# Local attention: each query and key column projected once, halves exchanged by DMA

### What does this kernel compute?

```python
h = shift_token(x)
qkv = h @ wqkv                       # 128 -> 3 * 512, 8 heads of 64
q, k, v = (to_heads(t) for t in split(qkv, 3))
q = l2norm(q) * qs
k = l2norm(k) * ksc
# rotary_xpos; rotate_half(x) = concat([-x2, x1]) of the two halves of 32
q = q * cos * scale + rotate_half(q) * sin * scale
k = k * cos / scale + rotate_half(k) * sin / scale
o = local_attention(q, k, v)         # windows of 64, each sees itself and the one before
x = x + o @ wo
```

### What was edited?

Queries and keys are projected once, into one bank each, four banks in turn. One VectorE instruction per projection multiplies the bank by both tables, after ScalarE has squared it. The sine table now goes with the plain rows. When the two projections of a batch have been multiplied, the SyncE queue issues four DMAs of 32 partitions each, which carry the product with the sine table to the other half of its head in a second SBUF buffer; GpSimd waits for all four and adds. Product buffers hold two batches of two projections, `crossed` likewise. The split weights shrink from five to three pieces per layer. Layout of tables and weights on the host follows.

```diff
@@ -869,7 +869,7 @@
 WARM_PRODUCTS = 2
-SPLIT_BESIDE = range(4, 4 + 2 * 10, 2)
+SPLIT_BESIDE = range(4, 4 + 2 * 6, 2)
 def phase_experts(c, d):
@@ -1489,11 +1489,11 @@
 Q_COLS = 32
-L_SPLIT = 5 * INNER
+L_SPLIT = 3 * INNER
 HX_SCALE = 2.0 ** 4
 QKV_SCALE = WEIGHT_SCALE * HX_SCALE
 L_PIECES = L_SPLIT // T
-L_COLS = 4 * INNER + INNER + NT * P + 2 * HID + 3 * P + 13
+L_COLS = L_SPLIT + NT * P + 2 * HID + 3 * P + 13
 class LocalWeights:
@@ -1520,9 +1520,9 @@
     def load(self, sp, d):
         sp.dma_start(self.all[:], d["l_weights"][self.l]).then_inc(self.here, 16)
-    def columns(self, q, half, at, n):
-
-        at += INNER * q + 2 * INNER * half
+    def columns(self, q, at, n):
+
+        at += INNER * q
         return self.parts[:, :, at:at + n]
     def high(self, act, n, first):
@@ -1569,7 +1569,7 @@
 PROJECTIONS = ((0, 0), (0, 1), (1, 0), (1, 1), (0, 2), (0, 3), (1, 2), (1, 3))
-TH = 3
+BATCHES = len(PROJECTIONS) // 2
 UNIT_ORDER = tuple((j, hg) for hg in range(2) for j in range(NT))
@@ -1594,7 +1594,8 @@
         scaled = halves_of(h2)
         sq_q, sq_k = ([ph.sb(f"l_sq_{n}{k}", [P, T]) for k in range(count)] for n, count in (("q", NT), ("k", 2)))
         rinv, ssm, tsum = ([ph.sb(f"l_{n}{k}", [P, T]) for k in range(2)] for n in ("rinv", "ss_k", "k_sum"))
-        th = [ph.sb(f"l_halves{k}", [P, 2, T]) for k in range(TH)]
+        products = [ph.sb(f"l_halves{k}", [P, 2, 2, T]) for k in range(2)]
+        crossed = [ph.sb(f"l_crossed{k}", [P, 2, T]) for k in range(2)]
         ssq, rq_rows = ph.sb("l_ss_q", [P, T]), ph.sb("l_rq_rows", [P, T])
         rq = ph.sb("l_rq", [P, NT * LH])
         probs, ptb = [ph.sb(f"l_probs{k}", [P, 4, KW]) for k in range(2)], [ph.sb(f"l_probs_own{k}", [P, 4 * P]) for k in range(2)]
@@ -1622,6 +1623,7 @@
             "weighed", "o_copied", "projected_out", "attended", "ny_low", "ny_high", "scaled", "shifts", "biases"))
         up, gelu, gated, down, fed, first_kept, carried, out_ready = (ph.sem(f"p5_{n}") for n in (
             "up", "gelu", "gated", "down", "fed", "first_kept", "carried", "out"))
+        cross = [ph.sem(f"p5_cross{b}") for b in range(BATCHES)]
         stored = c.stored
         def window(u):
@@ -1638,6 +1640,16 @@
         with nc.Block() as block:
             @block.sync
             def _(sp):
+                def exchange_halves(l, b):
+
+                    sp.wait_ge(halves, 2 * NT * l + 2 * b + 2)
+                    for at in range(0, P, LD // 2):
+                        to = at ^ (LD // 2)
+                        sp.dma_start(crossed[b % 2][to:to + LD // 2], products[b % 2][at:at + LD // 2, :, 1]).then_inc(cross[b], 16)
+
+                for l in range(DEPTH):
+                    for b in range(BATCHES):
+                        exchange_halves(l, b)
                 for p in range(2):
                     sp.wait_ge(out_ready, p + 1)
                     sp.dma_start(out[:, H * p:H * p + H], resid[p]).then_inc(stored, 16)
@@ -1659,10 +1671,11 @@
                     def add_halves(i):
                         q, mm = PROJECTIONS[i]
                         pool.wait_ge(halves, 2 * NT * l + i + 1)
+                        pool.wait_ge(cross[i // 2], 64 * (l + 1))
                         if q and mm >= 2:
                             pool.wait_ge(k_done, NT * l + mm - 1)
-                        nc.gpsimd.tensor_tensor(tsum[mm % 2][:] if q else qf[:, mm], th[i % TH][:, 0], th[i % TH][:, 1],
+                        nc.gpsimd.tensor_tensor(tsum[mm % 2][:] if q else qf[:, mm], products[i // 2 % 2][:, i % 2, 0], crossed[i // 2 % 2][:, i % 2],
                                                 ALU.add).then_inc(k_summed if q else q_summed, 1)
                     def normalise_keys(mm):
@@ -1701,10 +1714,9 @@
                     def project(i, parts=range(3)):
                         q, mm = PROJECTIONS[i]
-                        if i >= 2:
-                            pe.wait_ge(halves, 2 * NT * l + i - 1)
-                        for half in range(2):
-                            last = multiply(bank[2 * (i % 2) + half], w.columns(q, half, P * mm, P), hx_parts, parts)
+                        if i >= 4:
+                            pe.wait_ge(halves, 2 * NT * l + i - 3)
+                        last = multiply(bank[i % 4], w.columns(q, P * mm, P), hx_parts, parts)
                         if 2 in parts:
                             last.then_inc(projected, 1)
@@ -1730,7 +1742,7 @@
                     def values(j):
                         if j >= 2:
                             pe.wait_ge(v_copied, NT * l + j - 1)
-                        multiply(v_bank[j % 2], hx_parts[:, :, P * j:P * j + P], w.parts[:, :, 4 * INNER:]).then_inc(v_ready, 1)
+                        multiply(v_bank[j % 2], hx_parts[:, :, P * j:P * j + P], w.parts[:, :, 2 * INNER:]).then_inc(v_ready, 1)
                     def scores(u):
                         j, hg = UNIT_ORDER[u]
@@ -1739,7 +1751,7 @@
                         pe.wait_ge(q_summed, NT * l + 2 * hg + 2)
                         pe.wait_ge(k_done, NT * l + 2 * hg + 2)
                         if u < 2:
-                            pe.wait_ge(halves, 2 * NT * l + 2 * NT - 1 + u)
+                            pe.wait_ge(halves, 2 * NT * l + 2 * NT - 2 + 2 * u)
                         else:
                             pe.wait_ge(exped, 2 * (UNITS * l + u - 2) + 2)
                         for e in range(2):
@@ -1892,7 +1904,7 @@
                         act.wait_ge(projected, 2 * NT * l + i + 1)
                         if q and mm >= 2:
                             act.wait_ge(k_ss, NT * l + mm - 1)
-                        nc.scalar.activation((sq_k[mm % 2] if q else sq_q[mm])[:], bank[2 * (i % 2)], ACT.Square).then_inc(squared, 1)
+                        nc.scalar.activation((sq_k[mm % 2] if q else sq_q[mm])[:], bank[i % 4], ACT.Square).then_inc(squared, 1)
                     def key_inverse(mm):
                         act.wait_ge(k_ss_read, NT * l + mm + 1)
@@ -1979,16 +1991,15 @@
                     def turn_halves(i):
                         q = PROJECTIONS[i][0]
-                        dve.wait_ge(projected, 2 * NT * l + i + 1)
-                        if i >= TH:
-                            before, mm = PROJECTIONS[i - TH]
+                        if i >= 4:
+                            before, mm = PROJECTIONS[i - 4]
                             if before:
                                 dve.wait_ge(k_summed, NT * l + mm + 1)
                             else:
                                 dve.wait_ge(q_summed, NT * l + mm + 1)
-                        nc.vector.tensor_tensor(th[i % TH][:, 1], bank[2 * (i % 2) + 1], w.tab[:, 2 * q + 1], ALU.mult)
                         dve.wait_ge(squared, 2 * NT * l + i + 1)
-                        nc.vector.tensor_tensor(th[i % TH][:, 0], bank[2 * (i % 2)], w.tab[:, 2 * q], ALU.mult).then_inc(halves, 1)
+                        nc.vector.tensor_tensor(products[i // 2 % 2][:, i % 2], bank[i % 4].unsqueeze(1).to_broadcast([P, 2, T]),
+                                                w.tab[:, 2 * q:2 * q + 2], ALU.mult).then_inc(halves, 1)
                     def read_key_norm(mm):
                         dve.wait_ge(k_ss, NT * l + mm + 1)
@@ -2192,7 +2203,6 @@
                                       gain, shift, row_bias], axis=1)
     w = i["L1_ffn_wqkv"]
-    halves = lambda a: a.reshape(DEPTH, -1, LH, 2, LD // 2)[:, :, :, ::-1].reshape(DEPTH, -1, INNER)
     w_o = i["L1_ffn_wo"].reshape(DEPTH, NT, P, P).transpose(0, 2, 1, 3).reshape(DEPTH, P, NT * P)
     w2 = np.zeros((DEPTH, 3 * P, P), np.float32)
     w2[:, 0:HID] = i["L1_ffn_w2"]
@@ -2200,16 +2210,14 @@
     vec = np.zeros((DEPTH, P, 13), np.float32)
     for k, g in enumerate((i["L1_ffn_q_scale"], i["L1_ffn_k_scale"])):
-        vec[:, :, 2 * k] = np.tile(g, (1, 2))
-        vec[:, :, 2 * k + 1] = np.tile(np.roll(g, LD // 2, axis=1), (1, 2))
+        vec[:, :, 2 * k] = vec[:, :, 2 * k + 1] = np.tile(g, (1, 2))
     vec[:, :, 4] = i["L1_ffn_ln_g"]
     vec[:, :, 5] = i["L1_ffn_ln_b"]
     for ch, (at, rows) in enumerate(HC):
         vec[:, 0:rows, 6 + ch] = i["L1_ffn_b1"][:, at:at + rows]
         vec[:, 0:rows, 9 + ch] = i["L1_ffn_b1"][:, HID + at:HID + at + rows]
     vec[:, :, 12] = i["L1_ffn_b2"]
-    d["l_weights"] = np.concatenate([w[:, :, 0:2 * INNER], halves(w[:, :, 0:INNER]), halves(w[:, :, INNER:2 * INNER]), w[:, :, 2 * INNER:],
-                                     w_o, i["L1_ffn_w1"], w2, vec], axis=2)
+    d["l_weights"] = np.concatenate([w, w_o, i["L1_ffn_w1"], w2, vec], axis=2)
     half = np.arange(0, LD, 2, dtype=np.float32)
     freq = (1.0 / 10000.0 ** (half / np.float32(LD))).astype(np.float32).astype(np.float64)
     t = np.arange(T, dtype=np.float64)
@@ -2220,7 +2228,7 @@
     tables = np.zeros((P, 4, T), np.float32)
     for k, f in enumerate((scale, 1.0 / scale)):
         tables[:, 2 * k] = np.tile(cos * f, (4, 1))
```

(2 more changed lines are left out.)

### Where does the old version spend its time?

How to read it: one execution, slowest core, us unless ns; L and a number is a source line. 1 busy time by engine, 2 the same in 40 slices (tenths; PEclk the granted TensorE clock), 3 DMA queues, 4 the chain that set the end, 5 groups by cost and what they waited for, 6 DMA issues and landing times. The chain is left out here.

```text
span 464.2 us, 5571 instructions; the slowest of 8 cores (458.6 to 464.2 us)
## 1 busy us (share of the span) xinstructions
PE 398.2 (86%) x1930; PEld 173.8 (37%) x1930; DVE 275.0 (59%) x521; ACT 248.2 (53%) x523; POOL 168.7 (36%) x158
## 2 busy tenths in 40 slices
PE   4957998999999898699988768969989987989985
PEld 2612322332232232334422325633456632445652
DVE  0486446755675655457884498737656326765522
ACT  2742254554365447468874456324886252696443
POOL 2354039019205200008879073106564002754310
PEclk9967799999999999989999975599999988999999
DMA  8970000000000000491000000000000000000000
GB/s 212 335 216 2 0 1 1 0 1 0 0 1 1 2 0 1 145 324 79 0 1 1 0 0 0 1 0 1 2 1 0 1 0 0 2 1 1 1 0 23
DMA packets 3315, 15.78 MB, mean 34 GB/s; under 512 B 628, under 2 KB 1652, under 8 KB 2296
## 3 DMA queue, kind: packets, MB, share of 16 engines
q1 hardware_dynamic: 3288, 15.44, 10.8%
HBM read 15.17 MB, written 0.26 MB: 33 GB/s over the span
## 5 line engine op out<-in xcount | busy, mean ns | idle before, releaser
L787 DVE TENSOR_REDUCE max_wide<-psum 128x1 f32<-128x512 f32 x64 | 41.1, 684 | 20.0 <-PE psum L471 19.8
L657 ACT ACTIVATE probs<-psum 128x512 f32<-128x512 f32 x64 | 36.6, 593 | 25.6 <-PE psum L502 23.0
L922 POOL TENSOR_TENSOR hidden_parts<-hidden_gated,hidden_parts 128x512 f16<-128x512 f32 x32 | 38.6, 1233 | 26.1 <-ACT hidden_parts L991 26.1
L385 POOL TENSOR_TENSOR rot<-turned_halves 128x512 f32<-128x512 f32 x16 | 20.1, 1266 | 76.9 <-DVE turned_halves L780 76.9
L469 PE MATMUL psum<-angle_hi,rot_hi 128*128 128x512 f16 x64 | 24.1, 418 | 13.2 <-DVE max_wide L787 9.5
L1656 POOL TENSOR_TENSOR l_probs<-l_probs,l_prob_inverse 128x384 f32<-128x384 f32 (+1 forms) x32 | 24.0, 772 | 27.7 <-DVE l_prob_inverse L2016 27.7
L1926 ACT ACTIVATE l_probs<-psum,l_negmax,l_rq 128x192 f32<-128x192 f32 (+1 forms) x64 | 30.9, 493 | 3.8 <-DVE l_negmax L2011 3.6
L1069 DVE TENSOR_TENSOR hidden_gated<-hidden,psum 128x512 f32<-128x512 f32 x32 | 21.7, 682 | 11.7 <-PE psum L941 6.8
L497 PE MATMUL psum<-rot_hi,angle_hi 128*128 128x512 f16 x64 | 25.4, 397 | 1.6 <-ACT probs L657 1.0
L991 ACT ACTIVATE hidden_parts<-hidden_gated 128x512 f16<-128x512 f32 x32 | 20.1, 631 | 9.1 <-DVE hidden_gated L1069 9.1
L498 PE MATMUL psum<-rot_lo,angle_hi 128*128 128x512 f16 x64 | 24.8, 388 | 0.0
(11 more groups left out here) (335 smaller groups left out, 947.0 us busy)
## 6 DMA issues: line engine op xcount, KB each, us to landing
l_weights<-in_l_weights SPq DMA_DIRECT2D x2, 2075.5 KB, 16.6
keys<-in_keys SPq DMA_DIRECT2D x1, 2048.0 KB, 16.8
values<-in_values SPq DMA_DIRECT2D x1, 2048.0 KB, 23.6
l_consts<-in_l_consts SPq DMA_DIRECT2D x1, 1104.0 KB, 8.5
w_groups<-in_rel_w SPq DMA_DIRECT2D x1, 1088.0 KB, 8.1
wp_raw<-in_rel_wp SPq DMA_DIRECT2D x1, 1024.0 KB, 11.2
ss_weights<-in_ss_weights SPq DMA_DIRECT2D x1, 812.0 KB
pick_expert<-in_pick_expert SPq DMA_DIRECT2D x1, 768.0 KB, 25.8
```

The costliest lines, as they stand in the source:

```text
L385: nc.gpsimd.tensor_tensor(rot[:, r], half[:, r % 2, 0], half[:, r % 2, 1], ALU.add).then_inc(rot_ready, 1)
L657: nc.scalar.activation(probs[j % 2][:, 2 * pair + rr], score_ps[rr], ACT.Exp, scale=SCALE).then_inc(exped, 1)
L787: nc.vector.tensor_reduce(max_wide[:, k, pair, rr, 8:9], rough_ps[rr], AX_X, ALU.max).then_inc(maxed, 1)
L922: nc.gpsimd.tensor_tensor(hg_parts[x % (BEHIND + 1)][:, 1], hg[x % BEHIND][:], hg_parts[x % (BEHIND + 1)][:, 0], ALU.subtract).then_inc(lo ...
```

### How fast was the old version?

| | before |
|---|---|
| median of 3 runs | 464.85 us (464.71 to 465.23) |
| profiled execution, span of the slowest core | 464.2 us |
| TensorE (PE) busy | 398.2 us, 86% |
| VectorE (DVE) busy | 275.0 us, 59% |
| ScalarE (ACT) busy | 248.2 us, 53% |
| GpSimd (POOL) busy | 168.7 us, 36% |
| DMA moved | 15.78 MB |

### Did it help?

New time over old: 1.0334, so slower.

The changed kernel takes 481.37 us (median of 4 runs, 478.01 to 484.4); it stands to the kernel before as 1.0334, 95% interval 1.028 to 1.0388. It is slower. Executions in which a pair of cores or a die lags at a lower clock occur with the kernel before too (474.64 and 474.98 us, with cores 6 and 7 some 10 us behind the others), and the ratios leave out the plainest of them, while the medians hold all runs.

The account below looks back on a forecast made before the run. TensorE's projection products bound the stretch before the first scores; the exchange path then starts scores about 4 us later in each of two layers, 8 us more, less at most half a microsecond beside the experts: 472.5 us, range 466 to 483.

Parts of the forecast that it names:

- Slower, and by which path: Local attention before first scores: VectorE products, two exchanges and GpSimd sums become the longer path; slower 0.83.
- The size of one exchange: After each projection pair, four 128 KB transfers land between 1.7 and 5.5 us later; estimate 3.8 us, paid twice.
- The clock: TensorE in the longer idle time: a lower clock only helps explain the range's upper end, 483 us.
- The saving on TensorE: Projections before first scores: 24 of 60 split products per layer removed, about 5.2 us per layer, 10.4 us in all.
- Half a microsecond in the expert stage: Beside the experts: four weight splits fewer on ScalarE and VectorE give back half a microsecond at most.
- The strongest way to a faster kernel: Exchange transfers spread over all engines, land 1.7 us after the pair; both waits shrink, kernel 463 us; faster 0.12.

### Why was the prediction right in direction and too small?

The main cause of the loss is that the exchange of the halves through SBUF is waited for twice in a row ahead of the first scores of each layer; the smaller part is a lower clock of TensorE behind those waits, and that part the forecast of 472.5 us left out. With only one wait in a row and every transfer kept (buffers for all products, and the first keys normalised ahead of the later sums), the time from the start of a layer to its first scores fell from 25.3 and 24.4 us to 18.1 and 18.3 us on core 0, and the kernel from 481.4 to 469.4 us (1.0076 of the kernel before instead of 1.0334). With no exchange at all it was 18.0 and 18.4 us, and 463.4 us (0.9963).

- **Slower, and by which path: right.** The forecast named TensorE as the bound before, and as the longer path after: products of VectorE, exchange, sums on GpSimd, further products of VectorE that wait for the freed buffers, a second exchange, sums and key normalisations on GpSimd. The trace shows that path link by link, with VectorE idle 3.79 us for a sum and GpSimd idle 3.70 us for the next exchange.
- **The size of one exchange: too small.** The four transfers were put at 3.8 us from the finished pair of products, within 1.7 to 5.5, with about 1 us for each transfer after the first. It took 4.2 to 5.2 us, because SyncE issues the four transfers one after another, some 0.6 us each, and the last lands 2.3 to 3.1 us after its issue begins. With two exchanges per layer, hand-overs and two layers, the loss ahead of the scores was 10.0 us on core 0, and 8.2 to 10.0 us over the eight cores, where the forecast had 8. The Trainium skill, in "DMA: Bandwidth & Descriptors", section "Issuing engines are not separate DMA queues", says that the sequencer's time to start a DMA is usually small beside the transfer; here three issues ahead of the last one are about 1.9 us of 4.2, and the measurement decides.
- **The clock: the step that failed.** The sum put TensorE's clock behind the waits at nothing; a lower one was only a reason for the upper end of the range. Behind the waits the granted clock was 0.74 and 0.76 in the first 14 us of scores (0.88 and 1.00 before), and the parts behind the scores became 4.3 us longer on core 0 (3.8 to 5.1 us on six cores, some 12 us on two); on core 0 that is the larger part of the miss, beside the 2.0 us of the exchanges. With 26 products per layer that nobody reads, put into TensorE's idle time, the clock was 1.00 there and these parts were back at 108.5 us on that core, against 109.7 before the change and 114.0 with it. The rest, up to the median of 481.4 us, is two cores whose clock fell further in layer 2 (0.65 in the first 14 us of scores and 0.81 in the 28 us after them) in the profiled run of 484 us; two of the four runs took 478 us. Pairs of cores lag like that in some runs of the kernel before too, and no run shows that the change made these two fall. So the forecast of 7.6 us more stands against some 13.5 us in the runs of 478 us and 16.5 us in the median.
- **The saving on TensorE: right as work, not as time.** 24 products per layer fewer were put at 10.4 us for both layers, taken off TensorE's path. With the exchange left out, the first scores came only 3.3 us earlier than before for both layers together (36.4 against 39.7 us), and the kernel was at 0.9963 of the time before: the chain of VectorE's products, ScalarE's squares and the query norms takes over as bound 18 us into the layer.
- **Half a microsecond in the expert stage: not seen apart.** Fewer weight splits beside the experts were to give back that much. The local layers begin at 306.8 to 311.8 us before and 306.7 to 308.5 us after, and the cores differ by more than the term.
- **The strongest way to a faster kernel** was that the four transfers land 1.7 us after the pair of products. They took more than twice that; but one exchange in a row, hidden behind the query norms, got the scores as early as none (36.4 us for both layers in either kernel).

What stays open is what sets the clock: the filling with unread products that held it at 1.00 on five cores did not on three others, and in the kernel with buffers for all products it did not bring it to 1.00 (0.79 to 0.88). Open is also how the 7.3 us that the latter kernel without filling loses behind the scores on core 0 (117.0 against 109.7 us before) divide between the late sums on GpSimd and the clock.

### What carries over to other kernels?

Price an exchange through SBUF by its issues and its landing, and count how often it stands in a row: with buffers for two batches and a consumer that takes the third batch's sum ahead of what the next stage needs, the same latency was paid twice, and undoing that alone gave back 12 us of the 16.5 between the medians (10.4 of 14.4 us in the layers of core 0). Before work is taken off the engine that bounds a stretch, follow the next engine's chain through that stretch: 10.4 us of TensorE work were worth 3.3 us. A new wait of TensorE can be paid a second time in its clock, so read the granted clock of the stretch behind the wait, not only the wait.

### What did the runs show of the hardware?

- SyncE was taken up 0.585 to 0.765 us (median 0.597) by each issue of a 128 KB transfer between partitions of SBUF, and the transfer landed 2.3 to 3.1 us after its issue began. The lines of the exchange's tile in the changed kernel, core 2:

```profile
L1648 SPq DMA_DIRECT2D l_crossed<-l_halves x32: 585/597/765, 315.0 to 411.2; - x32
...
DMA to landing us min/median/max: 2.3/2.4/3.1
```

- TensorE's clock stood at 0.50 (1.2 GHz) for a whole stretch of 28 us in which TensorE had 28.00 us of busy time, on seven of eight cores of the kernel that normalised the first keys early but kept the buffers for two batches; score products of 64x192 took 605 ns there, against 375 ns on core 5 at 0.94. Just before, TensorE had stood idle 3.36 us on core 7, and 3.93 us on core 5, where the clock did not stay down. The Trainium skill, in "TensorE: Matmul & The Clock Gate", section "What's actually happening", says that the gate follows how busy the array has lately been. The filling of the changed kernel's wait with unread products agrees with that on five cores (1.00 instead of 0.74 to 0.80 in the first 14 us of scores of layer 1); the stretch of 28 us, busy by the profile and slow all the same, does not.
- The clock differed between cores that ran the same program in the same run: of the kernel just named, core 7 took 88.4 us for the first local layer at 0.50 in that stretch, core 5 took 81.3 us at 0.94.
